# Branch sums of a sample taken from VectorE to TensorE's PSUM accumulation, with orders relaid

**Trace summary.** How to read it: one execution, slowest core, us unless ns; L and a number is a source line. 1 busy time by engine, 2 the same in 40 slices (tenths; PEclk the granted TensorE clock), 3 DMA queues, 4 the chain that set the end, 5 groups by cost and what they waited for, 6 DMA issues and landing times.

```text
span 828.7 us, 11271 instructions; the slowest of 8 cores (823.0 to 828.7 us)
## 1 busy us (share of the span) xinstructions
PE 722.6 (87%) x4164; PEld 493.1 (59%) x4164; DVE 722.4 (87%) x674; ACT 543.9 (66%) x1099; POOL 1.8 (0%) x5
## 2 busy tenths in 40 slices
PE   1999889997988899998789999999767788788997
...
DVE  4654459998899999999999999999999999999723
ACT  5146755757699566777999925666764955485562
...
PEclk9999899998799999999999999999976799899999
...
GB/s 228 136 1 1 1 54 218 90 47 233 52 78 84 113 146 118 59 47 242 82 51 99 124 187 40 140 134 59 19 100 170 92 59 124 207 59 1 21 20 40
...
## 3 DMA queue, kind: packets, MB, share of 16 engines
...
## 4 chain that ended last, share of the span: by engine, by line
DVE 45%; PE 24%; issue 18%; ACT 6%; DMA 5%; SPq 1%; DVEq 0%; ACTq 0%
DVE hb L1636 19%; DVE hb L1657 10%; PE ps L941 7%; DVE hb L1618 6%; PE ps L919 6%; PE ps L884 4%; DVE ys L1517 3%; DMA b_t<-scr 2%; DMA c_t<-scr 2%; PE ps L897 2%; ACT msk L1213 1%; ACT da L1325 1%; DVE xa L1584 1%; DVE hb L1613 1%; DVE msk L1531 1%
## 5 line engine op out<-in xcount | busy, mean ns | idle before, releaser
L1636 DVE TENSOR_TENSOR_SCAN hb<-da,hb 128x1570 f32<-128x1570 f32 (+2 forms) x88 | 285.6, 3273 | 1.0
L941 PEld LDWEIGHTS ps<-down_k,ys 121*128 121x128 f32 x1152 | 144.4, 199 | 22.3 <-DVE ys L1517 9.3
L941 PE MATMUL ps<-down_k,ys 121*128 121x66 f32 (+2 forms) x1152 | 148.4, 282 | 9.9 <-DVE ys L1517 7.3
L919 PE MATMUL ps<-xt,up_k 123*121 123x256 f32 (+2 forms) x512 | 147.4, 428 | 8.5 <-ACT ys L1239 5.5
L855 PE MATMUL ps<-pad,conv_w 128*128 128x392 f32 x432 | 151.7, 498 | 0.2 <-ACT pad L1219 0.2
L1657 DVE TENSOR_TENSOR hb<-hb,c_t 128x3136 f32<-128x3136 f32 (+1 forms) x47 | 140.3, 2998 | 0.2
L1330 ACT ACTIVATE da<-dx_t,a_neg 128x784 f32<-128x784 f32 x128 | 113.6, 941 | 25.0 <-DVE hb L1636 24.1
L1239 ACT ACTIVATE ys<-ps 121x512 f32<-121x512 f32 x144 | 83.6, 593 | 61.3 <-PE ps L919 40.1
L855 PEld LDWEIGHTS ps<-pad,conv_w 128*128 128x128 f32 x432 | 81.1, 191 | 60.9 <-issue 5.4
L919 PEld LDWEIGHTS ps<-xt,up_k 123*121 123x121 f32 x512 | 82.5, 191 | 53.3 <-ACT ys L1239 25.0
L1618 DVE TENSOR_TENSOR hb<-dx_t,b_t 128x3136 f32<-128x3136 f32 x32 | 108.9, 3417 | 2.6 <-DMA b_t<-scr 2.1
...
## 6 DMA issues: line engine op xcount, KB each, us to landing
...
```

What stands on the lines that cost most here:

```text
L919: mm = nc.tensor.matmul(out[0:KP, at:at + len(tiles) * P], up_k[1 - p][0:KP + 2, 4 * a + b, :], x16[0:KP + 2, pa[0]:pa[-1] + 1:2, pb[0]:pb ...
L941: mm = nc.tensor.matmul(img(ps[:, reg, 0:17 * WW])[:, h + h0:h + h1, w + w0:w + w1], ys[0:KP, y % NY, at + n * P:at + (n + 1) * P], down_k ...
L1636: nc.vector.tensor_tensor_scan(h, a, b, 0.0, ALU.mult, ALU.add).then_inc(scan_done, 1)
```

**Old kernel.**

| | before |
|---|---|
| time, median of 3 runs | 836.39 us (835.27 to 838.18) |
| the profiled execution's own time | 830.54 us |
| its span on the slowest core | 828.7 us (cores 823.0 to 828.7) |
| granted TensorE clock, mean of that core | 0.950 |
| TensorE busy | 722.6 us (87%), 4164 matmuls |
| VectorE busy | 722.4 us (87%), 674 instructions |
| ScalarE busy | 543.9 us (66%) |

**Computes.**

```python
xz = _conv1x1(input_f, in_w, in_b)
x, z = jnp.split(xz, 2, axis=1)
f1 = _conv1x1(x, c1_w, c1_b)          # 28x28
f2 = _conv2s2(f1, c2_w, c2_b)         # 14x14
f3 = _conv2s2(f2, c3_w, c3_b)         # 7x7
...
y3 = _ssm(fx3, ...3) + jnp.flip(_ssm(jnp.flip(fx3, -1), ...3), 1)
y2_ = _up2(y3, h3, w3)
y2 = _ssm(fx2, ...2) + jnp.flip(_ssm(jnp.flip(fx2, -1), ...2), 1) + y2_
y1_ = _up2(y2, h2, w2)
y1 = _ssm(fx1, ...1) + jnp.flip(_ssm(jnp.flip(fx1, -1), ...2), 1) + y1_
out1 = y1.transpose(0, 2, 1).reshape(Bb, C, h1, w1)
out = out1 * jax.nn.silu(z)
return _conv1x1(out, out_w, out_b)
```

**Patch.** The sum of the branches moves to TensorE. A new step `ms` adds, into the slot's two PSUM banks, the scaled branch 2 (`y1`), both directions of the 14x14 branch (`y2`, now kept side by side in 392 columns, read with each column twice and once for each of the two row parities) and the scaled branch 3, each by a matmul with the identity. The gate reads the sum from PSUM. VectorE keeps the sum of the two 7x7 directions and adds it, upsampled, to the first half of `y2`. In `close` of the last sample the addition is dropped, and the gating of each half is a step of its own, `shut`. Narrow results (`f2`, `f3`, and `v`, `bc`, `cen`, `var` of branches 0 and 1) now take one bank of the slot each, and a step waits for the last users of the banks it takes. All four orders are laid anew; the diff shows a few lines of them.

```diff
-N_MIX = 11
-MIX_BASE = [0, 2, 6, 9]
+N_MIX = 7
+MIX_BASE = [0, 2, 5, 6]
...
+NARROW = {("f2",): 0, ("f3",): 1, ("v", 0): 0, ("bc", 0): 1, ("v", 1): 0, ("bc", 1): 1,
+          ("cen", 0): 0, ("var", 0): 1, ("cen", 1): 0, ("var", 1): 1}
...
 PE_ORDER = """
...
+gm1.2.0@2 ms@0 conv.2.0@2 bo.0@0 conv.2.1@2 bo.1@0 conv.2.2@2 z@1 conv.2.3@2 gm2.2.0@2 red.2@1 conv.2.4@2 turn.1.0.0@2
...
+down.0.0.8@2 red.10@3 up.0.1.3@2 up.0.1.4@2 up.0.1.5@2 red.11@3 cen.3@3 down.0.1.0@2 var.3@3 ms@3 down.0.1.1@2
...
 DVE_ORDER = """
...
-sp4.0@1 db.9@0 hc.10@0 sc.11.0@0 sc.11.1@0 sp4.1@1 hc.11@0 mix.1.2@0 mix.1.3@0 mix.2.0@0 mix.2.1@0 db.0@1 sc.0.0@1
-sc.1.0@1 sp4.2@1 hc.0@1 hc.1@1 mix.2.2@0 db.1@1 mix.3.0@0 sc.2.0@1 mix.3.1@0 mix.0.0@1 gate@0 sc.2.1@1 sc.3.0@1 hc.2@1
...
+hc.10@0 sc.11.0@0 sc.11.1@0 sp4.1@1 hc.11@0 db.0@1 sc.0.0@1 hc.0@1 sc.1.0@1 hc.1@1 mix.1.1@0 mix.1.2@0 mix.2.0@0
+db.1@1 sp4.2@1 mix.3.0@0 mix.0.0@1 mix.0.1@1 sc.2.0@1 gate@0 sc.2.1@1 sc.3.0@1 sc.3.1@1 hc.2@1 hc.3@1 db.2@1 sc.4.0@1
...
-        y2 = sb("y2", [P, LEN[1]])
+        y2 = sb("y2", [P, 2 * LEN[1]])
...
+            elif kind == "ms":
+                SLOT[(kind, s, a)] = len(slot_free)
+                slot_free.append((gated, s + (2 if s == X_KEPT else 1)))
...
+        def home(kind, *a):
+
+            return (NARROW[(kind, *a)],) if (kind, *a) in NARROW else (0, 1)
+
+        def spot(kind, *a):
+
+            return slot[:, home(kind, *a)[0]:2, :]
+
+        SLOT_BEFORE, last_in = {}, [None, None]
+        for (kind, s, a), i in SLOT.items():
+            SLOT_BEFORE[(kind, s, a)] = sorted({last_in[b] for b in home(kind, *a) if last_in[b] is not None})
+            for b in home(kind, *a):
+                last_in[b] = i
...
                 def take(kind, s, *a):
 
-                    i = SLOT[(kind, s, a)]
-                    if i:
-                        pe.wait_ge(*slot_free[i - 1])
-                    return slot
+                    for i in SLOT_BEFORE[(kind, s, a)]:
+                        pe.wait_ge(*slot_free[i])
+                    return spot(kind, *a)
...
+                def ms_of(s):
+
+                    out = take("ms", s)
+                    pe.wait_ge(mixed, N_MIX * s + MIX_BASE[3])
+                    for half in range(2):
+                        at = slice(half * HALF, (half + 1) * HALF)
+                        nc.tensor.matmul(out[:, half, 0:HALF], ident[:, :], y1[:, at], start=True, stop=False, skip_group_check=True)
+                        for d in range(2):
+                            coarse = img(y2[:, d * LEN[1]:(d + 1) * LEN[1]], HH // 2)[:, 7 * half:7 * half + 7, :]
+                            for r in range(2):
+                                fine = out[:, half, 0:HALF].rearrange("p (h w) -> p h w", w=WW)[:, r::2, :].rearrange("p h (w s) -> p h w s", s=2)
+                                nc.tensor.matmul(fine, ident[:, :], coarse.unsqueeze(3).broadcast_to([P, 7, WW // 2, 2]),
+                                                 start=False, stop=False, skip_group_check=True)
+                    for half in range(2):
+                        at = slice(half * HALF, (half + 1) * HALF)
+                        if s == X_KEPT:
+                            pe.wait_ge(closed, half + 1)
+                        elif half == 0:
+                            pe.wait_ge(mixed, N_MIX * (s + 1))
+                        mm = nc.tensor.matmul(out[:, half, 0:HALF], ident[:, :], ln_c(3)[:, at], start=False, stop=True, skip_group_check=True)
+                        if s == X_KEPT and half == 0:
+                            mm.then_inc(first_summed, 1)
+                    mm.then_inc(slot_full, 1)
...
-                        dst = y1 if q == 2 else ln_c(q)
+                        if q == 1 and s:
+                            dve.wait_ge(slot_full, full("ms", s - 1))
+                        dst = y1 if q == 2 else y2 if q == 1 else ln_c(q)
...
-                    dve.wait_ge(mixed, m + (1 if n == 1 or q == 2 else 2))
-                    if n == 1 and q == 3:
-                        nc.vector.tensor_tensor(y1[:, :], y1[:, :], ln_c(q), ALU.add).then_inc(mixed, 1)
+                    dve.wait_ge(mixed, m + (1 if q == 0 else 0))
+                    if q == 0:
+                        h = LEN[2]
+                        nc.vector.tensor_tensor(y3[:, :], vb[:, 0:h], vb[:, h:2 * h], ALU.add).then_inc(mixed, 1)
                         return
-                    if n == 1 and q < 2:
-                        fine, h = (y3, y2)[q], LEN[lev]
-                        nc.vector.tensor_tensor(fine[:, :], vb[:, 0:h], vb[:, h:2 * h], ALU.add).then_inc(mixed, 1)
-                        return
-
-                    r = n - (2 if q == 1 else 1)
-                    fine, coarse, side = (y2, y3, HH // 2) if q == 1 else (y1, y2, HH)
-                    o = img(fine[:, :], side)[:, r:side:2, :].rearrange("p h (w s) -> p h w s", s=2)
-                    nc.vector.tensor_tensor(o, o, img(coarse[:, :], side // 2).unsqueeze(3).broadcast_to([P, side // 2, side // 2, 2]),
+
+                    r = n - 1
+                    dve.wait_ge(mixed, m + 1)
+                    o = img(y2[:, 0:LEN[1]], HH // 2)[:, r:HH // 2:2, :].rearrange("p h (w s) -> p h w s", s=2)
+                    nc.vector.tensor_tensor(o, o, img(y3[:, :], HH // 4).unsqueeze(3).broadcast_to([P, HH // 4, HH // 4, 2]),
                                             ALU.add).then_inc(mixed, 1)
...
-                    dve.wait_ge(closed, 2 * half + 1)
-                    nc.vector.tensor_tensor(y1[:, at], y1[:, at], ln_c(q)[:, at], ALU.add).then_inc(closed, 1)
-                    dve.wait_ge(closed, 2 * half + 2)
-                    nc.vector.scalar_tensor_tensor(out=y1[:, at], in0=y1[:, at], scalar=bias_sum[:, 0:1], in1=z_of_sample(s)[:, at],
+
+                def shut(s, half):
+
+                    at = slice(half * HALF, (half + 1) * HALF)
+                    if half == 0:
+                        dve.wait_ge(first_summed, 1)
+                        dve.wait_ge(z_copied, s + 1)
+                    else:
+                        dve.wait_ge(slot_full, full("ms", s))
+                    nc.vector.scalar_tensor_tensor(out=y1[:, at], in0=slot[:, half, 0:HALF], scalar=bias_sum[:, 0:1], in1=z_of_sample(s)[:, at],
                                                    op0=ALU.add, op1=ALU.mult).then_inc(gated, 1)
 
                 def gate(s):
 
-                    dve.wait_ge(mixed, N_MIX * (s + 1))
+                    dve.wait_ge(slot_full, full("ms", s))
                     dve.wait_ge(z_copied, s + 1)
...
-                    nc.vector.scalar_tensor_tensor(out=y1[:, :], in0=y1[:, :], scalar=bias_sum[:, 0:1], in1=z_of_sample(s),
+                    nc.vector.scalar_tensor_tensor(out=two(y1[:, :]), in0=slot[:, :, 0:HALF], scalar=bias_sum[:, 0:1], in1=two(z_of_sample(s)),
                                                    op0=ALU.add, op1=ALU.mult).then_inc(gated, 1)
```

More of the change, by code:

```diff
@@ L123 @@
 SP_ORDER = """
[L124 to L133, removed]
+load.1@1 load.0@1 sx.0.2@0 bcw.0@0 bl.0@0 cl.0@0 sx.1.3@0 bcw.1@0 bl.1@0 spill@0 sx.2.2@0 bcw.2@0 load.1@2 cl.1@0
+sx.2.3@0 sx.2.1@0 bl.3@0 bl.2@0 cl.2@0 sx.2.0@0 load.0@2 bl.4@0 cl.3@0 bl.5@0 cl.4@0 sx.3.0@0 sx.3.1@0 cl.5@0 sx.3.3@0
+bl.6@0 bl.7@0 sx.3.2@0 cl.6@0 cl.8@0 bl.8@0 cl.7@0 cl.9@0 bl.9@0 bcw.0@1 bl.0@1 spill@1 sx.0.2@1 sx.1.3@1 cl.0@1
+bcw.1@1 bl.1@1 back@0 bcw.2@1 cl.1@1 bl.3@1 sx.2.1@1 bl.2@1 sx.2.0@1 sx.2.3@1 sx.2.2@1 bl.5@1 cl.2@1 cl.3@1 bl.4@1
+bl.6@1 cl.4@1 sx.3.2@1 sx.3.0@1 sx.3.3@1 cl.5@1 sx.3.1@1 cl.7@1 bl.7@1 spill@2 load.0@3 cl.6@1 bl.9@1 load.1@3 bl.8@1
+bcw.0@2 bcw.1@2 cl.9@1 cl.8@1 bl.0@2 bcw.2@2 sx.0.2@2 cl.0@2 cl.1@2 store.0@0 bl.1@2 sx.1.3@2 sx.2.1@2 store.1@0
+sx.2.3@2 bl.2@2 bl.3@2 sx.2.0@2 cl.2@2 sx.2.2@2 cl.4@2 cl.3@2 bl.4@2 cl.5@2 back@1 bl.5@2 sx.3.1@2 sx.3.0@2 bl.6@2
+sx.3.2@2 bl.7@2 sx.3.3@2 bl.8@2 cl.6@2 cl.8@2 cl.7@2 cl.9@2 bl.9@2 sx.0.2@3 bcw.0@3 cl.0@3 bl.0@3 sx.1.3@3 bcw.1@3
+bl.1@3 sx.2.2@3 bcw.2@3 cl.2@3 cl.1@3 sx.2.3@3 sx.2.0@3 sx.2.1@3 bl.2@3 cl.3@3 bl.3@3 bl.5@3 bl.4@3 bl.7@3 cl.4@3
+sx.3.3@3 sx.3.0@3 cl.5@3 bl.6@3 sx.3.2@3 sx.3.1@3 store.0@1 store.1@1 back@2 cl.6@3 bl.8@3 cl.7@3 bl.9@3 cl.8@3 cl.9@3
 store.0@2 store.1@2 store.0@3 store.1@3
@@ L145 @@
[L145 to L149, removed]
@@ new lines @@
+down.1.1.3@0 up.1.1.5@0 up.1.1.6@0 up.1.1.7@0 up.1.1.8@0 down.1.1.4@0 down.1.1.5@0 down.1.1.6@0 down.1.1.7@0
+down.1.1.8@0 gm1.3.0@0 gm2.3.0@0 gm1.3.1@0 gm2.3.1@0 f1@0 f2@0 f3@0 v.0@0 conv.0.0@1 v.1@0 bc.0@0 bc.1@0 conv.0.1@1
+conv.0.2@1 conv.0.3@1 v.2@0 conv.0.4@1 yi.0@0 yi.1@0 red.0@0 red.1@0 bc.2@0 conv.0.5@1 z@0 conv.1.0@1 conv.1.1@1
+conv.1.2@1 cen.0@0 conv.1.3@1 var.0@0 conv.1.4@1 conv.1.5@1 gm1.2.0@1 red.2@0 gm2.2.0@1 conv.2.0@1 turn.1.0.0@1
+turn.1.0.1@1 red.3@0 turn.1.0.2@1 turn.1.0.3@1 conv.2.1@1 cen.1@0 up.1.0.0@1 up.1.0.1@1 up.1.0.2@1 up.1.0.3@1
@@ new lines @@
+conv.3.0@1 yi.2@0 var.1@0 conv.3.1@1 red.4@0 conv.3.2@1 v.3@0 conv.3.3@1 conv.2.2@1 conv.2.3@1 conv.2.4@1 conv.2.5@1
```

(80 more changed lines are left out.)

210 lines of the change are left out of this document (63 added, 147 removed).

**Predicted.** The prediction took VectorE to set the pace between 300 and 600 us, as long as TensorE keeps up. It summed 836.4 - 7.3 - 1.0 = 828.1 us and predicted 828 us, 80% between 820 and 835.

**Effect.** Run time went up by 0.61%.

The changed kernel takes 840.72 us (median of 9 runs) beside 836.06 us for the kernel before in the same runs: a ratio of 1.0061, 95% interval 1.0040 to 1.0083. It is slower by about 5 us, where 8 us less were forecast. The profiled execution took 842.28 us. Medians count every execution, while ratios and mean spans leave out those in which one die was slowed at a lower granted clock.

The account below looks back on a forecast made before the run.

Parts of the forecast that it names:

- VectorE's forecast gain: First three samples, 285 to 760 us: additions taken from VectorE, the limit there, shorten the kernel by 7.3 us.
- The relaid orders can only save waits: Relaid orders and separate banks can only save VectorE's few waits early on; counted as nothing.
- In the tail about 4.8 us of matmuls are added: Tail, TensorE busy 63.9 of 68 us: about 4.8 us of matmuls added, partly under existing waits; nothing charged.
- the changed closing: Last sample's closing chain: two additions, about 0.97 us, and two upsampling additions go, a TensorE trip comes; 1 us gained.
- The way to the other side: Sum holds slot banks, VectorE waits at gates for late TensorE, filler enters tail: about 842 us; slower given 0.11.
- The price of the matmuls: TensorE, per sample: four matmuls of 392 columns at about 0.5 us, eight of 196 at about 0.34, some 4.8 us.

**Why the prediction was wrong.**

**Main cause.** The span is cut here at the last scan product, VectorE's last multiplication by `c_t`, which ends the scans of the last sample; what follows is the tail. The kernel is slower because the tail grew from 59.4 to 64.5 us while VectorE's forecast gain ahead of it, 7.3 us, came back as waits. The last sample's sum costs about 5 us: it stands at a place in the tail where TensorE has no free time. In the changed kernel with the tail's order put back as before, this sum alone makes the difference between 838.37 us (with it) and 833.34 us (summed on VectorE instead; timed in different sessions, 4.5 us by the ratios), and the tail lasts 63.9 or 58.8 us. In the second case the kernel is no slower than before, ratio 0.9988 (0.9964 to 1.0012), and no faster either: VectorE's gain, which should have outweighed such a loss, did not come through. The sum is not the only thing that fills the tail. The tail's relaid order lengthens it nearly as much by itself (63.3 us without this sum), so that in the kernel as changed, leaving this sum to VectorE gave back at most 2 us (838.60 us).

- *VectorE is the limit between 285 and 760 us, so 7.3 us of additions taken from it there shorten the kernel by 7.3 us.* The work did go (VectorE busy 715.1 us instead of 722.4), but the last scan product ended 2.8 us later, not 7.3 us earlier. This step failed. A VectorE that is busy 99.83 and 99.97 of 100 us under one order doesn't mean that the other engines and the DMA could follow a faster one: under the relaid orders, the sum on TensorE brought the last scan product forward by 1.7 us alone (770.0 instead of 771.7 us with the additions left on VectorE). VectorE's idle time between 285 and 775 us was 5.0 us before, 9.2 us under the relaid orders alone and 15.6 us with the sum as well, so the waits took up all of the work saved. With the eight upsampling matmuls left out of the sums of the first three samples (and the last sample summed on VectorE, the tail in its old order), the product came 1.9 us earlier; so TensorE's load is a part of it. That the rest belongs to ScalarE's and the DMA's own chains is read from who ended the waits; no run took those chains away, and that part of the cause stays open.
- *The relaid orders can only save waits; I give them nothing.* Failed: by themselves they cost. With the additions on VectorE as before, the relaid orders and the separate banks took 841.31 us, ratio 1.0086 (1.0062 to 1.0109), and the last scan product came 4.5 us later. Orders and banks were not tried apart from each other. Nor could the sums do without a new order: put into the old one they made TensorE's queue late, and VectorE waited over 5 us at a time for reductions behind a sum (853.39 us; with other places, and the last sample's sum left on VectorE, 848.63 us).
- *In the tail about 4.8 us of matmuls are added, partly under waits, and I charge nothing.* Failed, and with the tail's relaid order this is the step that turned the sign: 5.3 us of matmuls in a row, and 5.0 us of time. The row that the prediction itself quoted, TensorE busy 63.9 of 68 us there, left little room.
- *For the last sample the changed closing brings 1 us.* Failed: the closing did shed its two additions, but then VectorE waited 2.4 us for the sum between the second scaling and the gating; from the last scan product to the end of the gating it took 9.9 us before and 10.6 us after (core 0).
- *The way to the other side: gates waiting for the sum, filler in the tail, 842 us.* The time was close, the first half of the way was not: in the changed kernel VectorE did not wait at the first two gates, and at the third for 0 to 1.1 us depending on the core (median 0.1 us), since steps of VectorE stand ahead of each gate and hide the sum. The held banks did hold up TensorE where the sums stood in the orders of before: there it waited 1.4 to 6.0 us for the third sample's gate to free them. The second half of the way named the tail, though as displaced filler work and not as the sum's own matmuls.
- *The price of the matmuls, 4.8 us per sample.* Near the 5.3 us measured in the tail, but by two errors that cancel: the mean of a row is that of one instruction, and each float32 matmul is two of them (TensorE's count rose by 96 for the 48 matmuls of the sums), while in a row of them one begins well before the other's 0.5 us are over (four instructions of 392 columns in 1.48 us).

In the tail the two changes hide each other. Without the last sample's sum, but in the relaid order, it still took 63.3 us, since a clip that TensorE waited for stood behind the closing on VectorE (2.96 us of TensorE's wait at that place); with the sum, in the old order, 63.9 us. Only both put back gave 58.8 us.

The Trainium skill's page "Perfetto Trace Analysis", in its section "Identifying the Most-Contended Engine", takes the share of time in which an engine executes as the way to find the bottleneck engine. This case's trace agrees only up to a point: the share named VectorE (99.83 of 100 us), and 7 us less work for it ahead of the tail brought the last scan product forward by 1.7 us under the same orders.
